# Decoder layer on eight cores: bias table loaded last, constants built by half rows, FFN weights requested later, row maxima of two heads per instruction

### Which function is being tuned?

```python
# causal self-attention, scores / sqrt(256)
scores = jnp.einsum('...hqd,...hkd->...hqk', q, k) / np.sqrt(d_model)
scores = jnp.where(causal, scores, -1e+30)
x = layernorm(x + softmax(scores) @ v @ w_o)
# cross-attention over ctx, with biases, scores * 16 ** -0.5
qh, kh, vh = x @ Wq.T + bq, ctx @ Wk.T + bk, ctx @ Wv.T + bv
x = layernorm(x + softmax(qh kh^T * scale) @ vh @ Wo.T + bo)
# gated FFN with dequantised weights
h = silu(x @ wg.T) * (x @ wu.T)
x = layernorm(x + h @ wd.T)
```

### What was edited?

- Row maxima: one VectorE reduction over both heads of a pair, reading two neighbouring banks, in place of two. TensorE reuses the two banks when that one instruction is done.
- The bias table is loaded last and no longer holds the column of ones, which is built on the chip.
- Constants: VectorE clears them, GpSimd writes only the first 64 rows of mask and identity, VectorE copies them to the other 64.
- The FFN weights are requested by GpSimd after the last maxima of s1 have been sent, between its mask steps of s1.
- Projections: the high-by-high products come first, and TensorE starts them before the low parts exist; the low parts are waited for in the middle.
- The memset of the cross-attention values' padding goes from the middle of stage s1 to the start.
- The order tables of all engines are written anew; project2.s0.0 now stands ahead of project.s0.1.

```diff
-    if kind in ("scores", "exps"):
+    if kind == "exps":
         return kind, what, n // 2
...
             for name in ("x0", "sq0", "sk0"):
                 load(name)
-            sp.dma_start(b_qk[:], bias_qk).then_inc(arrived["b_qk"], 16)
...
             load("co")
+            sp.dma_start(b_qk[:], bias_qk).then_inc(arrived["b_qk"], 16)
...
                     if kind == "scores":
-                        for wait in ended(pe, "dve", ("scores", what, 2 * n + at)):
+                        for wait in ended(pe, "dve", ("scores", what, n)):
                             pe.wait_ge(*wait)
...
-                return [(l(k), r(k)) for k in range(DK) for l, r in ((lhs[0], rhs[0]), (lhs[1], rhs[0]), (lhs[0], rhs[1]))]
+                return [(l(k), r(k)) for l, r in ((lhs[0], rhs[0]), (lhs[1], rhs[0]), (lhs[0], rhs[1])) for k in range(DK)]
...
-                    pair(sides, phase=int(kind == "project2")).then_inc(sem["made"], 1)
+                    if kind == "project":
...
+                        for name in operands:
+                            for wait in ended(pe, "act", ("round", name, 0)):
+                                pe.wait_ge(*wait)
+                        pair([side[0:DK] for side in sides], phase=0)
+                        for name in operands:
+                            for wait in rounded(pe, name):
+                                pe.wait_ge(*wait)
+                        pair([side[DK:] for side in sides], phase=0, begins=False).then_inc(sem["made"], 1)
...
+                if step == ("const", "clear", 0):
+                    nc.vector.memset(select[:].bitcast(f32), 0.0).then_inc(sem["constants_dve"], 1)
+                if step == ("const", "clear", 1):
+                    for t in (ident_between, causal, ident, one_row):
+                        nc.vector.memset(t[:], 0.0)
+                    nc.vector.memset(half[:], -0.5).then_inc(sem["constants_dve"], 1)
+                if step == ("const", "copies", 0):
+                    for wait in ended(dve, "pool", ("const", "mask", 0)):
+                        dve.wait_ge(*wait)
+                    nc.vector.tensor_copy(ident_between[SLOT:P, :], ident_between[0:SLOT, :])
+                    nc.vector.tensor_copy(causal[SLOT:P, :], causal[0:SLOT, :]).then_inc(sem["constants_dve"], 1)
...
-                    nc.vector.tensor_reduce(neg_max[:, int(what[1]), 0:blocks_of, head_index(n)],
-                                            bank_of(step)[:, 0:(512 if what[0] == "c" else 3 * P)].rearrange("p (t k) -> p t k", t=blocks_of),
-                                            AX, ALU.max, negate=True).then_inc(sem["row_max"], 1)
+                    group, at = divmod(n, GROUP_HEADS // 2)
+                    of_both = neg_max[:, int(what[1])].rearrange("p t (g i q) -> p g i q t", g=MAX_GROUPS, i=2)[:, group, :, at, 0:blocks_of]
+                    nc.vector.tensor_reduce(of_both, two_banks(step)[:, :, 0:(512 if what[0] == "c" else 3 * P)]
+                                            .rearrange("p i (t k) -> p i t k", t=blocks_of), AX, ALU.max, negate=True).then_inc(sem["row_max"], 1)
...
                 if kind == "load":
+                    pool.wait_ge(sem["max_sent_s1_1"], 16)
                     pool.dma_start(flat(gate_up), w_gate_up).then_inc(arrived["gate_up"], 16)
                     pool.dma_start(flat(down_w), w_down).then_inc(arrived["down"], 16)
```

More of the change, by code:

```diff
@@ L49 @@
     "pe": """
[L50 to L74, removed]
@@ L75 @@
-        down.0.4 chunk.1.4@34 down.0.5 chunk.1.5@01 chunk2.1.4.5 down.1.0@56 down.1.1.2.3.4.5
+        project.s0.0@01 project2.s0.0 project.s0.1@23 project2.s0.1 stack.sq0.0@45 stack.sk0.0@67 project.s1.0@01
+        stack.sq0.1@23 project2.s1.0 scores.s0.0@45 stack.sk0.1@67 scores.s0.1@23 scores.s0.2@45 scores.s0.3@67
+        project.s1.1@23 scores.s0.4@01 project2.s1.1 maxima.s0.0@45 stack.sk1.0@67 stack.sq1.0@01 scores.s0.5@45
+        stack.sk1.1@23 scores.s0.6@01 scores.s0.7@67 exps.s0.0@45 exps.s0.1@23 scores.s1.0@01 maxima.s0.1@45
@@ new lines @@
+        exps.s0.2@67 scores.s1.1@23 exps.s0.3@01 scores.s1.2@45 stack.sq1.1@67 value.sv.0@23 scores.s1.3@01
+        value2.sv.0 exps.s0.4@45 scores.s1.4@67 exps.s0.5@01 weigh.s0.0@2 weigh.s0.1 exps.s0.6@34 scores.s1.5@56
+        exps.s0.7@07 normalise.s0.0@12 scores.s1.6@34 weigh.s0.2@5 weigh.s0.3 maxima.s1.0@67 turn.s0.0@01
+        scores.s1.7@23 normalise.s0.1@45 output.s0.0@67 project.ck0.0@01 output.s0.1 turn.s0.1@23 project2.ck0.0
+        output.s0.2 exps.s1.0@45 output.s0.3 stack.ck0.1@23 value.sv.1@01 maxima.s1.1@67 value2.sv.1 exps.s1.1@23
@@ new lines @@
+        transpose.x1.0@67 transpose.x1.1@45 exps.s1.2@01 exps.s1.3@23 stack.ck0.0@67 project.cq0.0@45 exps.s1.4@23
+        project2.cq0.0 exps.s1.5@01 weigh.s1.0@6 stack.cq0.0@27 exps.s1.6@34 weigh.s1.1 exps.s1.7@05 scores.c0.0@12
+        weigh.s1.2@7 scores.c0.1@34 normalise.s1.0@56 scores.c0.2@01 weigh.s1.3 project.ck1.0@23 turn.s1.0@45
+        normalise.s1.1@67 project2.ck1.0 output.s1.0@01 turn.s1.1@45 scores.c0.3@67 output.s1.1.2.3 stack.cq0.1@45
+        maxima.c0.0@67 stack.ck1.1@23 scores.c0.4@01 stack.ck1.0@45 value.cv.0@67 transpose.x1.2@23 value2.cv.0
@@ new lines @@
+        transpose.x1.3@01 exps.c0.0@23 scores.c0.5@67 project.cq1.0@01 scores.c0.6@23 project2.cq1.0 scores.c0.7@45
+        exps.c0.1@67 exps.c0.2@23 stack.cq1.0@01 stack.cq1.1@67 maxima.c0.1@45 scores.c1.0@01 scores.c1.1@23
+        exps.c0.3@45 weigh.c0.0@6 scores.c1.2@01 exps.c0.4@47 weigh.c0.1 scores.c1.3@23 exps.c0.5@45 scores.c1.4@01
+        exps.c0.6@67 maxima.c1.0@23 normalise.c0.0@45 exps.c0.7@23 scores.c1.5@01 weigh.c0.2@6 scores.c1.6@45
+        exps.c1.0@27 scores.c1.7@01 weigh.c0.3 exps.c1.1@34 value.cv.1@25 turn.c0.0@67 normalise.c0.1@01
@@ new lines @@
+        maxima.c1.1@34 value2.cv.1 exps.c1.2@67 output.c0.0@01 turn.c0.1@34 output.c0.1 exps.c1.3@25 output.c0.2
+        exps.c1.4@34 exps.c1.5@67 output.c0.3 weigh.c1.0@2 exps.c1.6@35 exps.c1.7@04 weigh.c1.1 weigh.c1.2@1
+        normalise.c1.0@67 transpose.x2.1@23 transpose.x2.0@45 weigh.c1.3 turn.c1.0@67 chunk.0.0@02 normalise.c1.1@34
+        output.c1.0@15 chunk.0.1@67 output.c1.1 turn.c1.1@34 chunk2.0.0.1 output.c1.2 chunk.0.2@34 output.c1.3
+        chunk.0.3@67 chunk2.0.2.3 chunk.0.4@02 chunk.0.5@15 chunk2.0.4.5 transpose.x2.3@34 transpose.x2.2@67
@@ L76 @@
+        down.0.0@02 down.0.1 chunk.1.0@34 down.0.2 chunk.1.1@67 chunk2.1.0 chunk.1.2@15 chunk2.1.1 down.0.3
+        chunk.1.3@34 down.0.4 chunk2.1.3.2 chunk.1.4@67 down.0.5 chunk.1.5@34 chunk2.1.4.5 down.1.0@15
+        down.1.1.2.3.4.5
 """,
     "act": """
-        round.x0.0 round.sq0.0 round.sk0.0 round.sq1.0 round.sk1.0 round.x1.0 project.sq0.0 project.sk0.0
-        project.sq0.1 project.sk0.1 stack.sq0.1 stack.sk0.0 stack.sq0.3.2 stack.sk0.3 round.sv.0 round.ctx0.0
-        round.cq.0 project.sq1.0 project.sk1.0 round.ck.0 round.ctx1.0 project.sq1.1 maxima.s0.0 project.sk1.1
@@ L81 @@
[L81 to L90, removed]
+        round.x0.0 round.sq0.0 round.sk0.0 round.sq1.0 round.sk1.0 round.x1.0 project.sk0.0 project.sq0.0 round.sv.0
@@ new lines @@
+        project.sq0.1 project.sk0.1 stack.sq0.1 round.ck.0 stack.sk0.1 stack.sq0.3 project.sq1.0 stack.sk0.2
+        project.sk1.0 stack.sk0.3 round.ctx1.0 round.ctx0.0 project.sq1.1 maxima.s0.0 project.sk1.1 stack.sk1.0
+        stack.sq1.0 stack.sk1.1.2.3 exps.s0.1.0.3.2 maxima.s0.1 exps.s0.4.5.7.6 round.cv.0 stack.sq1.2 value.sv.1
+        exps.s0.9.8 round.cq.0 exps.s0.10.11.12.13.15.14 unweigh.s0.1 maxima.s1.0 project.ck0.1.0 exps.s1.1
+        stack.ck0.3.2 maxima.s1.1 exps.s1.0 value.sv.3 exps.s1.3 transpose.x1.0 exps.s1.2 transpose.x1.1
@@ new lines @@
+        exps.s1.7.6.4.5.9.8 project.cq0.0.1 exps.s1.10.11 stack.cq0.0 exps.s1.13.12.15.14 unweigh.s1.1 turn.s1.0
+        project.ck1.1 turn.s1.1 project.ck1.0 stack.cq0.3.2 maxima.c0.0 stack.ck1.2.3 transpose.x1.2 stack.ck1.0
+        transpose.x1.3 exps.c0.0.1 stack.ck1.1 project.cq1.1.0 exps.c0.2.3.4 stack.cq1.0 exps.c0.5 maxima.c0.1
+        stack.cq1.3 exps.c0.7.6.9.8 unweigh.c0.0 exps.c0.10.11.13 maxima.c1.0 exps.c0.12.15.14 exps.c1.0.1
+        unweigh.c0.1 exps.c1.2.3 turn.c0.0 maxima.c1.1 exps.c1.5 turn.c0.1 exps.c1.4.7.6.8.9.10.11.13.12.15.14
@@ L91 @@
+        transpose.x2.1.0 unweigh.c1.1 table.silu.0 gate.0.1.0 split.0.0 gate.0.3.2 split.0.1 gate.0.4 split.0.2
+        gate.0.5 transpose.x2.3.2 split.0.4.3 gate.1.0 split.0.5 gate.1.1 split.1.0 gate.1.3 split.1.1 gate.1.2
+        split.1.3.2 gate.1.4.5 split.1.4.5
 """,
     "dve": """
-        roundlo.x0.0 roundlo.sk0.0 roundlo.sq1.0 roundlo.sk1.0 roundlo.x1.0 project.sq0.0 project.sk0.0 project.sq0.1
-        project.sk0.1 stack.sq0.0 stack.sk0.1.2 scores.s0.0.1.3.2.7.6.5.4 project.sk1.0 gather.s0.0 project.sq1.0
@@ L95 @@
[L95 to L104, removed]
@@ L105 @@
-        turn.c1.1 up.0.0 output.c1.0.1 stats.c1.0.1 norm.c1.0 up.0.1.2 norm.c1.1 up.0.3.4 transpose.x2.2.3 up.0.5
```

(99 more changed lines are left out.)

42 lines of the change are left out of this document (13 added, 29 removed).

### Where does the old version spend its time?

How to read it: one execution, slowest core, us unless ns; L and a number is a source line. 1 busy time by engine, 2 the same in 40 slices (tenths; PEclk the granted TensorE clock), 3 DMA queues, 4 the chain that set the end, 5 groups by cost and what they waited for, 6 DMA issues and landing times.

```text
span 123.2 us, 3489 instructions; the slowest of 8 cores (117.9 to 123.2 us)
## 1 busy us (share of the span) xinstructions
PE 104.5 (85%) x1419; PEld 85.4 (69%) x1419; DVE 87.7 (71%) x213; ACT 75.6 (61%) x169; POOL 45.0 (37%) x91
## 2 busy tenths in 40 slices
PE   6538999988299998999997978989999899999910
PEld 2128989877267897766876855565965699999910
DVE  0523889998047898557899999899548749727981
ACT  4323696996145379796347698796779634736500
POOL 6875032978245017685007100000006015423921
PEclk9997799999958999999999999999999999999995
DMA  2599960099400000000000000000000000000022
GB/s 74 160 240 305 275 229 0 5 295 318 160 5 3 5 5 3 0 5 0 5 0 0 8 0 1 1 8 0 3 5 0 3 5 0 3 0 5 0 85 85
DMA packets 3792, 7.11 MB, mean 58 GB/s; under 512 B 512, under 2 KB 2112, under 8 KB 3648
## 3 DMA queue, kind: packets, MB, share of 16 engines
q1 hardware_dynamic: 3488, 4.53, 12.0%
q0 software_dynamic: 288, 2.36, 5.6%
HBM read 6.29 MB, written 0.52 MB: 55 GB/s over the span
## 4 chain that ended last, share of the span: by engine, by line
PE 51%; DVE 18%; ACT 10%; DMA 9%; POOL 4%; issue 3%; SPq 1%; POOLq 1%; ACTq 0%
PE psum L506 18%; PE psum L671 9%; DVE neg_max L908 9%; PE psum L736 5%; PE psum L722 5%; DMA stack_q<-max_t 5%; DMA probs<-halves_dram 4%; ACT probs L815 4%; PE psum L594 3%; PE psum L515 3%; PE psum L614 3%; ACT stack_sk L750 2%; PE psum L650 2%; POOL probs L1070 2%; DVE bn L968 1%
## 5 line engine op out<-in xcount | busy, mean ns | idle before, releaser
L908 DVE TENSOR_REDUCE neg_max<-psum 128x3 f32<-128x384 f32 (+1 forms) x64 | 36.1, 618 | 6.5 <-PE psum L630 4.5
L815 ACT ACTIVATE probs<-psum 128x384 f32<-128x384 f32 (+1 forms) x64 | 30.5, 544 | 9.8 <-PE psum L653 7.5
L1070 POOL TENSOR_SCALAR_AFFINE_SELECT probs<-probs 128x256 f32<-128x256 f32 x32 | 12.4, 409 | 14.5 <-ACT probs L815 14.4
L1060 POOL TENSOR_TENSOR rstd_x<-spread_x,half 128x1 f32<-128x1 f32 x8 | 4.9, 613 | 34.3 <-DVE spread_x L970 34.2
L506 PE MATMUL psum<-turned_x_hi,w_hi 64*128 64x256 f32 x48 | 8.3, 319 | 3.8 <-DVE w_lo L886 3.7
L1064 POOL TENSOR_TENSOR stack_ck<-hidden,stack_q 128x256 fp32r<-128x256 f32 x8 | 5.9, 738 | 13.0 <-ACT stack_q L830 12.8
L506 PE MATMUL psum<-w_whole,o_turned 64*128 64x256 f32 x64 | 9.7, 391 | 0.1
L650 PE MATMUL psum<-stack_q,stack_sk 64*128 64x256 f32 x32 | 6.3, 380 | 3.0 <-DMA stack_q<-max_t 2.6
L506 PEld LDWEIGHTS psum<-turned_x_hi,w_hi 64*128 64x128 f32 x48 | 5.5, 203 | 4.6 <-DVE w_lo L886 4.3
L671 PE MATMUL psum<-probs,values_cv 128*32 128x256 f32 x128 | 8.4, 384 | 0.2 <-ACT probs L815 0.2
L752 ACT CAST stack_q<-psum 128x512 fp32r<-128x512 f32 x12 | 6.7, 592 | 2.6 <-PE psum L594 2.6
(11 more groups left out here) (144 smaller groups left out, 321.3 us busy)
## 6 DMA issues: line engine op xcount, KB each, us to landing
gate_up<-gate_up_dram POOLq DMA_DIRECT2D x1, 1536.0 KB, 9.8
down_w<-down_dram POOLq DMA_DIRECT2D x1, 768.0 KB, 10.9
o_un<-x_turned_dram SPq DMA_DIRECT2D x2, 256.0 KB, 4.5
probs<-halves_dram SPq DMA_DIRECT2D x4, 128.0 KB, 4.2
r<-ctx_turned_dram SPq DMA_DIRECT2D x2, 256.0 KB, 7.6
x<-blocks_dram SPq DMA_DIRECT2D x2, 256.0 KB, 8.6
x_in<-x_dram SPq DMA_DIRECT2D x1, 512.0 KB, 9.6
w_whole<-blocks_dram SPq DMA_DIRECT2D x2, 256.0 KB, 9.4
```

The costliest lines, as they stand in the source:

```text
L815: nc.scalar.activation(probs[:, slot, 0:width], bank_of(step)[:, 0:width], ACT.Exp, scale=CROSS_SCALE if what[0] == "c" else SELF_SCALE).t ...
L908: nc.vector.tensor_reduce(neg_max[:, int(what[1]), 0:blocks_of, head_index(n)], bank_of(step)[:, 0:(512 if what[0] == "c" else 3 * P)].rea ...
L1060: nc.gpsimd.tensor_tensor(rstds[which][:, t:t + 1], spread[which][:, t:t + 1], half[:], ALU.pow).then_inc(sem["rstd"], 1)
L1070: nc.gpsimd.affine_select(out=on_diagonal, in_=on_diagonal, compare_op=ALU.is_ge, fill=0.0, base=0, pattern=[[0, 2], [1, P]], channel_mult ...
```

### How fast was the old version?

| what | before |
|---|---|
| median of 3 runs | 125.57 us |
| profiled execution's own time | 124.96 us |
| span of its slowest core (profiled here) | 123.2 us |
| spans of the other cores | 117.9 to 123.2 us |
| mean granted TensorE clock of that core | 0.958 |
| TensorE / VectorE / ScalarE / GpSimd busy | 104.5 / 87.7 / 75.6 / 45.0 us |

### What did the forecast say?

The prediction saw no single bound: a chain through TensorE (51%), then VectorE's row maxima and two transfers. It summed 2.5 + 0.5 + 1 + 0.5 + 1 - 0.7 = 4.8 us, so 125.6 - 4.8 = 120.8 us, range 118.0 to 124.2.

### Did it help?

Change in run time: -5.0%.

| what | before | after |
|---|---|---|
| median | 125.72 us (124.18 to 126.33, 4 runs) | 119.31 us (118.88 to 120.39, 4 runs) |
| ratio | | 0.950, 95% interval 0.938 to 0.963 |
| profiled execution's own time | 124.96 us | 118.88 us |
| spans of the eight cores in it | 117.9 to 123.2 us | 116.2 to 117.2 us |
| TensorE / VectorE / ScalarE / GpSimd busy | 104.5 / 87.7 / 75.6 / 45.0 us | 102.4 / 89.2 / 74.5 / 41.8 us |

What follows compares the result with a forecast made beforehand.

Steps and rivals of the forecast that it cites:

- The largest term, the maxima DMA: DMA of the second half of the s0 maxima: 5.62 us should need about 2, giving TensorE back 2.5 us.
- The clock: Behind TensorE's hole at the s0 maxima, 1.6 us were lost to reduced clock; 0.5 us counted as coming back.
- The start: Second weight halves take 5.51 us; one issue less and new orders bring the first scores forward by about 1 us.
- The paired maxima: VectorE's row maxima, one instruction per pair: about 3 us saved over 32 pairs, a third on the chain, 1 us.
- banks that come free in twos: Cost set against the paired row maxima: banks come free later, 0.5 to 1 us, entered as 0.7.
- GpSimd's memset of the cross-attention values' padding: A memset of 0.84 us leaves the chain of stage s1, counted as a gain of 0.5 us.
- The way to slower: In c0 and c1, paired maxima starve TensorE and ScalarE, 0.3 us a pair: 128.5 us; slower by over 2%: 0.05.
- The FFN at the end: The last 25 us of the kernel, bound by TensorE, were to stay as they are.

### Why was the prediction right, and where its sum was off?

The measured 119.31 us lie in the range of 118.0 to 124.2 us, and the direction was forecast with 0.74. The gain was 6.4 us where 4.8 were forecast. That the sum came this near owes something to luck: it adds parts that do not add, and alone the late request gave 2.4 us and all the rest together 0.4 us.

**Main cause.** The gain hangs on when the FFN weights are requested. With the early request put back into the new kernel, and everything else left, it took 125.41 us, 0.996 of the time before: all 6.1 us are lost again. Requested early, the 2.3 MB of FFN weights are in flight between 22 and 33 us, and so are the 8 KB of row maxima without which TensorE cannot compute the further logits of s0. On the slowest core their DMA took 5.62 us before and 7.09 us with the early request put back, and landed at 33 us both times, although it was sent 1.2 us sooner. On the eight cores of one execution with the early request the maxima landed at 30.2 to 31.0 us where the last weights landed by 32.0 us, and at 33.0 to 33.4 us where those took until 33.1 to 35.0 us. With the late request TensorE was busy 5.98 us of the 6.00 from 27 to 33 us, where it had been 3.40. The Trainium skill, "DMA: Bandwidth & Descriptors", section "Issuing engines are not separate DMA queues", states that DMAs issued by different engines run on the same 16 DMA engines and interleave; the trace agrees: the maxima went out on SyncE's queue and the weights on GpSimd's, the 16 engines were 0.82 to 0.86 busy in that stretch on the slowest cores, and the 8 KB landed only about when the 2.3 MB did.

**The largest term, the maxima DMA, counted with 2.5 us and 0.5 us for the clock.** The mechanism was right. Its size, 3.0 us, is near what the late request gave alone in the old kernel (125.82 to 123.37 us, 2.4 us; 1.6 to 3.6 us by the interval). In the new kernel it was worth 6.1 us. The step that failed is the addition: the terms are not independent. The other parts of the change, counted with 1.8 us in sum, were together worth 0.4 us with the weights early (125.82 to 125.41) and 4.1 us with the weights late (123.37 to 119.31; 3.6 us by the ratios 0.979 and 0.950), since with the weights early a core that reaches the maxima sooner only waits longer for the same landing.

**The clock, counted with 0.5 us, was sized too small.** In the kernel before, the slowest core had lost 1.6 us to it behind the wait for the maxima. With the early request put back, a core that idled 1.8 us there kept the full clock and came in 2.2 us later than after; one that idled 3.7 us ran at a granted 0.77 over the next 15 us, lost 3.5 us by it, and came in 6.9 us later. On that core the granted clock was 0.50, 1.2 in place of 2.4 GHz, from 34 to 39 us, right behind the idle time, and full again from 40 us. The Trainium skill, "TensorE: Matmul & The Clock Gate", section "Part 1: The HAM clock gate", names a gate on the clock, with 1.2 and 2.4 GHz as its two states, set by "how busy the PE has been recently"; these rows agree, in the two levels and in the fall behind the idle time.

**The start, where TensorE waits for the second weight halves, counted with 1 us.** The change there moved the latest core by 1.1 us and the earliest not at all: the first maxima of s0 were sent between 19.5 and 21.8 us by core before, and between 19.7 and 20.7 us after. The bias table's part in it is not shown. With the weights late and the table last in the old orders the kernel took 123.67 us, no better than the 123.37 us with the weights late alone, so that this part of the argument fell there. In the new kernel with the table back in fourth place one run of four took 120.31 us, and the other three, 122.3 to 124.3 us, had one core at 120.6 to 122.6 us and the others at 116.5 to 119.3. With TensorE waiting for the low parts before a projection's first product, two runs took 120.70 and 120.98 us against 119.31, 1.5 us more with overlapping intervals, and two took 123.00 and 123.29 us. The prediction argued from one core. In the old kernel the late second weight halves cost one core 3.7 us of TensorE idling and a clock of 0.72 between 10 and 16 us, and another 1.0 us and nothing, and the slowest sets the time.

**The paired maxima, counted with 1 us less 0.7 for banks that come free in twos.** With two instructions per pair and the same hand-over of banks the kernel took 120.24 us, 0.9 us more, with overlapping intervals; a pair saves 0.06 us of VectorE, not the 0.1 that was counted. The price of freeing banks in twos was not measured by itself; on the slowest core TensorE's matmuls waited for row maxima 0.6 us in all before and 1.0 us after, so little of the feared 0.5 to 1 us shows.

**GpSimd's memset of the cross-attention values' padding, counted with 0.5 us,** left the chain, as was said. What it gave was not tried alone.

**The way to slower**, starved engines in c0 and c1 at 0.3 us a pair and 128.5 us, did not come, and its price was not worked out: 0.3 us over the 16 pairs of c0 and c1 is 4.8 us, which only uses up the forecast gain. No drop of the clock shows in c0 and c1 after the change on any core, where the old orders had one near 66 us on two of eight cores, and on three with the weights late. The weights land at 59.5 us (asked for at 48.1, 11.4 us to landing), and the first maxima of c0 are copied at 59.6, so the two just miss each other. The FFN at the end stayed as it was, as forecast: from its first down product to the last normalisation it takes 15.2 us before and 15.5 after.

**Left open.** How the about 4 us that appear with the weights late split among the new orders, the early high products, the bias table's place and the paired maxima; the last three, each undone alone, cost from 0.9 us (the maxima) to 1.5 us or more, none of it clear of the noise, and they were not undone together. Why a transfer is late on one core and not on another is not shown either.
